# The last FFN tile's two quantising ranges taken one after the other instead of step by step together

### Which function is being tuned?

```python
h = layernorm(x) * (1 + cb) + sb
gate = fp4_linear(h, w_gate); y = fp4_linear(h, w_up)
h = silu(gate) * y                       # 1408 columns
x = x + gb * fp4_linear(h, w_down)       # 512 columns

def fp4_quant_dequant(x):                # on both operands of every fp4_linear
    xb = x.reshape(..., 16)              # blocks of 16
    scale = max(max(abs(xb)) / 6.0, 1e-12)
    xn = xb / scale
    q = GRID[searchsorted(MID, abs(xn))] * sign(xn) * scale
```

### What does the change do?

On the last tile alone, ScalarE takes the SiLU of the third chunk before it makes the first range's rounding step. VectorE rounds and scales the first range (1024 columns) before it normalises the rest (384). The DMA transposes go in the order high and low half of the first range, then high and low half of the rest, each with its own semaphore, and the down product multiplies in that order. No instruction is added to the computation or taken out.

```diff
-                    for half, done, loaded in ((0, h_hi_ready, last_hi_loaded), (1, h_lo_ready, last_lo_loaded)):
-                        for n, (c0, c1) in enumerate(H_PARTS):
+                    for n, (c0, c1) in enumerate(H_PARTS):
+                        for half, done in ((0, h_hi_ready), (1, h_lo_ready)):
                             sp.wait_ge(done, LAST + 1 + n)
                             sp.nop(nofuse=True)
                             sp.dma_start(hT[1][:, half, c0 // P:c1 // P, :], h_half[1][:, half, c0:c1],
-                                         transpose=True).then_inc(loaded, 16)
+                                         transpose=True).then_inc(last_loaded[n][half], 16)
...
                     if b == B - 1 and last:
+                        for n in range(2):
+                            silu(i, p, b, n + 1)
                         for n, (c0, c1) in enumerate(H_PARTS):
-                            silu(i, p, b, n + 1)
                             steps_of_h(i, p, n, slice(c0, c1))
-                        for n, (c0, c1) in enumerate(H_PARTS):
                             h_hi(i, p, n, slice(c0, c1))
...
-                    pe.wait_ge(last_hi_loaded, 16 * len(H_PARTS))
                     pe.wait_ge(gated_ready, LAST - 1)
-                    for k in range(KF):
-                        for wt in (wd_hi, wd_lo):
-                            pe.matmul(d_bank[1][:, :], hT[1][:, 0, k, :], wt[:, k, :],
-                                      start=(k == 0 and wt is wd_hi), stop=False)
-                    pe.wait_ge(last_lo_loaded, 16 * len(H_PARTS))
-                    for k in range(KF):
-                        last = pe.matmul(d_bank[1][:, :], hT[1][:, 1, k, :], wd_hi[:, k, :],
-                                         start=False, stop=(k == KF - 1))
+                    for n, (c0, c1) in enumerate(H_PARTS):
+                        pe.wait_ge(last_loaded[n][0], 16)
+                        for k in range(c0 // P, c1 // P):
+                            for wt in (wd_hi, wd_lo):
+                                pe.matmul(d_bank[1][:, :], hT[1][:, 0, k, :], wt[:, k, :],
+                                          start=(k == 0 and wt is wd_hi), stop=False)
+                        pe.wait_ge(last_loaded[n][1], 16)
+                        for k in range(c0 // P, c1 // P):
+                            last = pe.matmul(d_bank[1][:, :], hT[1][:, 1, k, :], wd_hi[:, k, :],
+                                             start=False, stop=(k == KF - 1))
                     last.then_inc(down_ready, 1)
...
-                    at = [(n, slice(c0, c1)) for n, (c0, c1) in enumerate(H_PARTS)]
-                    for n, cut in at:
-                        hidden(LAST, 1, B - 1, n + 1)
-                        h_max(LAST, 1, n, cut)
-                        h_scale(LAST, 1, n, cut)
-                        h_recip(LAST, 1, n, cut)
-                        if cut.stop == F:
-                            h_largest(LAST, 1, n)
-                            h_power(LAST, 1)
-                        h_y(LAST, 1, n, cut)
-                    for n, cut in at:
-                        h_magic(LAST, 1, n, cut)
-                        h_round(LAST, 1, n, cut)
-                    for n, cut in at:
-                        h_quantised(LAST, 1, n, cut)
+                    first, rest = [slice(c0, c1) for c0, c1 in H_PARTS]
+                    hidden(LAST, 1, B - 1, 1)
+                    h_max(LAST, 1, 0, first)
+                    h_scale(LAST, 1, 0, first)
+                    h_recip(LAST, 1, 0, first)
+                    h_y(LAST, 1, 0, first)
+                    hidden(LAST, 1, B - 1, 2)
+                    h_max(LAST, 1, 1, rest)
+                    h_scale(LAST, 1, 1, rest)
+                    h_largest(LAST, 1, 1)
+                    h_power(LAST, 1)
+                    h_magic(LAST, 1, 0, first)
+                    h_round(LAST, 1, 0, first)
+                    h_quantised(LAST, 1, 0, first)
+                    h_recip(LAST, 1, 1, rest)
+                    h_y(LAST, 1, 1, rest)
                     gate_out(LAST - 2, 1, B - 1)
-                    for n, cut in at:
-                        h_lo(LAST, 1, n, cut)
+                    h_lo(LAST, 1, 0, first)
+                    h_magic(LAST, 1, 1, rest)
+                    h_round(LAST, 1, 1, rest)
+                    h_quantised(LAST, 1, 1, rest)
+                    h_lo(LAST, 1, 1, rest)
```

More of the change, by code:

```diff
@@ L334, in adaln_block_kernel @@
         hT_hi_loaded, hT_lo_loaded = ([sem(f"hT_{n}_loaded{p}") for p in range(2)] for n in ("hi", "lo"))
-        last_hi_loaded, last_lo_loaded, last_x2_ready = sem("last_hi_loaded"), sem("last_lo_loaded"), sem("last_x2_ready")
+        last_loaded, last_x2_ready = [[sem(f"last_{h}_loaded{n}") for h in ("hi", "lo")] for n in range(2)], sem("last_x2_ready")
         f_bn_ready, f_mv_ready, f_var_ready = sem("f_bn_ready"), sem("f_mv_ready"), sem("f_var_ready")
```

### What does the profiler show before the change?

The page is one execution under the profiler, slowest core; times in us unless marked ns, Lnnn a source line. Parts: engine busy times, 40 slices in busy tenths (PEclk is TensorE's granted clock), DMA queues, the critical chain, the costliest instruction groups (busy, mean ns, idle before and its releaser), DMA issues.

```text
span 1965.3 us, 27185 instructions
## 1 busy us (share of the span) xinstructions
PE 1937.0 (99%) x9403; PEld 927.9 (47%) x9403; DVE 1688.0 (86%) x2106; ACT 629.8 (32%) x885; POOL 1200.1 (61%) x1072
## 2 busy tenths in 40 slices
PE   7999999999999999999999999999999999999998
PEld 3444444444444444444444444444444444444443
DVE  7786867676869999999999999999999999999985
ACT  4333433433423323233233232323323222332321
POOL 1554765546535776677677667667767766766731
PEclk9999999999999999999999999999999999999999
DMA  8866676657552433433433443343343333334232
GB/s 291 271 182 139 174 169 156 166 152 189 138 116 75 103 73 84 96 72 77 97 78 72 91 90 73 83 99 73 75 96 81 72 89 91 72 80 100 67 75 63
DMA packets 421251, 218.22 MB, mean 111 GB/s; under 512 B 359858, under 2 KB 359870, under 8 KB 421188
## 3 DMA queue, kind: packets, MB, share of 16 engines
q1 hardware_dynamic: 421188, 217.39, 45.2%
HBM read 95.43 MB, written 33.57 MB: 66 GB/s over the span
## 4 chain that ended last, share of the span: by engine, by line
PE 89%; DVE 4%; DMA 2%; POOL 1%; issue 1%; SPq 1%; ACT 1%; DVEq 0%; POOLq 0%
PE bank L1067 44%; PE bank L986 20%; PE bank L1087 15%; PE bank L1091 7%; PE bank L1011 1%; SPq L398 1%; DMA arena<-in_L_attn_x_dram 1%; DVE arena L1291 0%; DVE arena L1162 0%; DVE bn L1151 0%; PE bank L925 0%; PE bank L1102 0%; DMA arena<-in_L_ffn_w_up_dram 0%; POOL arena L568 0%; DMA arena<-arena 0%
## 5 line engine op out<-in xcount | busy, mean ns | idle before, releaser
L1067 PE MATMUL bank<-wgu_hi,arena 128*128 128x512 f16 (+1 forms) x3072 | 870.5, 362 | 2.0 <-DVE arena L1400 2.0
L1067 PE MATMUL bank<-wgu_lo,arena 128*128 128x512 f16 (+1 forms) x1536 | 555.8, 362 | 0.0
L986 PE MATMUL bank<-arena,wq_hi 128*128 128x512 f16 x1536 | 456.9, 379 | 3.4 <-DMA arena<-arena 2.3
L1067 PEld LDWEIGHTS bank<-wgu_hi,arena 128*128 128x128 f16 x3072 | 300.9, 98 | 311.0 <-issue 4.0
L986 PE MATMUL bank<-arena,wq_lo 128*128 128x512 f16 x768 | 291.1, 379 | 0.0
L1087 PE MATMUL bank<-wd_hi,arena 128*128 128x512 f16 x693 | 262.6, 379 | 0.0
L1087 PE MATMUL bank<-wd_lo,arena 128*128 128x512 f16 x693 | 262.6, 379 | 0.0
L986 PEld LDWEIGHTS bank<-arena,wq_hi 128*128 128x128 f16 x1536 | 149.9, 98 | 178.2 <-DMA arena<-arena 2.8
L1067 PEld LDWEIGHTS bank<-wgu_lo,arena 128*128 128x128 f16 x1536 | 150.4, 98 | 154.0 <-issue 0.6
L1400 DVE SCALAR_TENSOR_TENSOR arena<-bank,small,arena 128x512 f32<-128x512 f32 (+1 forms) x192 | 134.1, 700 | 88.6 <-PE bank L1067 82.6
L663 POOL TENSOR_TENSOR arena<-arena 128x512 f32<-128x512 f32 x63 | 153.2, 2432 | 92.4 <-DVE arena L1475 92.4
(11 more groups left out here) (162 smaller groups left out, 2748.2 us busy)
## 6 DMA issues: line engine op xcount, KB each, us to landing
arena<-in_L_attn_x_dram SPq DMA_DIRECT2D x32, 1024.0 KB, 5.9
arena<-x_scratch SPq DMA_DIRECT2D x128, 256.0 KB, 3.2
x_scratch<-arena SPq DMA_DIRECT2D x16, 1024.0 KB, 4.4
out_dram<-arena SPq DMA_DIRECT2D x64, 256.0 KB, 3.1
arena<-in_L_wmod_dram SPq DMA_DIRECT2D x6, 1024.0 KB, 14.2
arena<-arena SPq DMA_TRANSPOSE x258, 3.5
wgu_hi<-in_L_ffn_w_gate_dram SPq DMA_DIRECT2D x1, 2816.0 KB, 12.1
wgu_lo<-in_L_ffn_w_up_dram SPq DMA_DIRECT2D x1, 2816.0 KB, 19.0
```

The lines of the kernel that those rows point to most:

```text
L986: last = pe.matmul(dst[m % 2][:, :].rearrange("p (j t) -> p j t", j=NJ), w[:, k, at], uT[p][:, half, :, k, :], start=(n == 0), stop=(n == ...
L1067: last = pe.matmul(dst[n][:, 0:w], xT[p][:, half, k, :], wt[:, k, cut], start=(m == 0), stop=(m == 3 * KD - 1))
```

### What were the times without the change?

| what | value |
|---|---|
| median of 3 runs | 1967.26 us (1966.83 to 1967.97) |
| the profiled execution | 1967.09 us, span 1965.3 us |
| TensorE busy over the span | 99% (1937.0 us) |
| TensorE busy, 1945 to 1950 us | 2.45 of 5.00 us |
| TensorE busy, 1950 to 1955 us | 3.08 of 5.00 us, granted clock 0.71 |
| granted clock, 1940 to 1950 us | 1.00 |
| granted clock, 1952.5 to 1955.5 us | 0.50 |
| chain that ended last, by engine | PE 89%, DVE 4%, DMA 2%, the rest under 2% each |

### What was predicted before the run?

TensorE was taken to bound nearly the whole span, with the last tile's chain setting the end. An earlier start of 3.6 us plus 1.9 from the clock, 5.5, less 0.2 for slips, gave 1962.0 us, range 1960.6 to 1964.3.

### What happened to the run time?

The kernel needs nearly the same time, 0.22% less.

| | before | with the change |
|---|---|---|
| median | 1967.35 us (1965.3 to 1968.73, 20 runs) | 1962.95 us (1960.67 to 1967.15, 20 runs) |
| ratio to before | 1 | 0.9978, 95% interval 0.9971 to 0.9985 |
| span of the profiled execution | 1965.3 us | 1959.8 us |

The kernel became about 4.4 us faster; by the interval of the ratio it is 3.0 to 5.7 us. Single runs of one kernel lie up to 6.5 us apart, more than what most parts of this change are worth, so the parts are read from traces, one of each kernel.

A forecast was written before the change was run, and what follows sets the result against it.

The forecast's parts named there:

- The earlier start: Ahead of the last tile's down product: idle 1.59, normalising about 0.5 and rounding 1.05 us leave; product starts 3.6 us sooner.
- The clock: In the last down product: TensorE's clock stays up, so 22 matmuls take 4.7 us instead of 6.61, worth 1.9 us.
- The step that missed: Last tile's transposes: later pieces land before their matmuls, near 1950.0, 1951.8 and 1953.3; residual just in time, by 1955.5.
- The rest's high half: Third transpose of the last tile: expected to land near 1951.8 us, ahead of its matmuls.
- The residual: Its load, issued behind the last tile's transposes, should land just in time, by 1955.5 us.
- slips: Allowance of 0.2 us taken off the 5.5 us gain for small slips.
- The side that was feared: Last tile: transposes land later, clock drops, residual comes after the product; whole gain lost, 1968.0 us; no separate chance given.

### Why was the prediction right, and which terms of it were off?

Times here are in us. "Tail" is the time from the end of the second-last tile's down product to the end of the span, 17.85 before and 12.98 with the change. Each tail is read from one trace of its kernel; the ratios are to the kernel before, from medians of 10 to 20 runs of the kernel in question.

**The main cause.** The last tile's down product started 0.89 behind the product ahead of it instead of 4.47, which is 3.58, and the clock stayed at 1.00 (2.4 GHz) where it had fallen to 0.50 (1.2 GHz), which is 1.7. From that came off 0.26 for a residual that arrived late and 0.16 for a transpose that did. The sum is 4.86, the tails differ by 4.87, and the medians by 4.4, with a ratio of 0.9978 (0.9971 to 0.9985).

**The earlier start: right.** The prediction summed what left the first range's way (1.59 of VectorE's idle time, 0.5 of normalising, 1.05 of rounding, 3.1 in all) and forecast a start 3.6 sooner. The other 0.5 is that the product no longer waits for the rest's high half, which is in the forecast's landing time without being named. Measured is 3.58. Counted from the second-last product's end, the first transpose went out 3.01 sooner, as a new wait of 0.29 on GpSimd took some back, and the product started 3.24 behind it instead of 3.81.

Half of the 3.58 is the third SiLU's place: moved alone in the old kernel it shortened the gap by 1.67, and taken back out of the whole change it cost 1.79. The other half needs both orders at once, VectorE's and that of turning and multiplying, which the prediction did not ask. With ScalarE and VectorE in the changed order but the turning and the product as before, TensorE still waited for the rest's high half, now later: gap 4.69, tail 19.23, ratio 1.0004 (0.9995 to 1.0014). With only the turning and the product in the changed order, the first range was computed no earlier: gap 4.05, tail 18.51, ratio 1.0000 (0.9990 to 1.0010). Of these two tails 1.1 and 1.0 is the product's, which had 13 slow matmuls instead of the 8 of before; without that they would be about 18.1 and 17.5, an estimate. Even so neither comes near the 12.98 of both together.

**The clock: the mechanism was right, the size 1.9 against 1.7.** Filling the old gap with 20 matmuls that nobody reads left the start of the last product where it was, and its first 22 matmuls took 4.92 instead of 6.61 (tail 16.12, ratio 0.9983, 0.9974 to 0.9993). The DMA engines were as busy in that stretch as before (shares of 0.97 and 0.95), so the slow pace was the clock's. The prediction set 6.61, which runs to the end of the last of the 22 matmuls, against 22 times 0.215, 4.7, which leaves out that the last one runs on for its own length; with that they take 4.92, and the clock's share is 1.7. The Trainium skill, in "TensorE: Matmul & The Clock Gate", section "What's actually happening", names two states of the array's clock, 1.2 and 2.4 GHz; the windows here agree, with 0.50 and 1.00, and means between them only where a window holds a change. It also says that the number of slow matmuls at a kernel's start differs from run to run of one kernel; no run here shows that for a gap in its middle, as each kernel has one trace. The five kernels whose clock fell had 8 or 13 slow matmuls, so what the clock costs is 1.7 with 8 and 2.7 to 2.8 with 13 (products of 8.99, and of 10.01 and 10.12, against 7.30 with the gap filled). That the clock stays up in every execution of the changed kernel is not shown either.

**Which of the pieces buys the clock.** Without the third SiLU ahead, the rest of the change left a gap of 2.68, the clock fell, and the tail was 16.06. So by the traces the SiLU's place is worth 3.1 of the 4.87: 1.79 in the gap and 1.53 through the clock, less 0.24, as the residual was then not late. Moved alone in the old kernel, it brought 1.65, all as time, since a gap of 2.80 was still long enough for the clock to fall. Without the changed turning the gap was 4.69. The SiLU ahead and the changed turning with VectorE's old order were not run together; by the two alone (1.67 and 0.42 off 4.47) the gap would be about 2.4, an estimate, and whether the clock falls there is open.

**The step that missed: that the rest's pieces land ahead of their matmuls and the residual just in time.** The rest's high half was forecast to land near 1951.8, and its matmuls began at 1953.04, which held the product up by 0.16. The forecast counted on the trace before, which reaches this tile 0.63 later, so the miss is 1.9. Two reasons are seen. The transpose went out at 1949.13 and took 3.9 to land, which is 1953.0; the longest landing before was 3.3, so that is 0.6. The other is on VectorE: the rounding of the rest's 384 columns took 1.50 instead of 0.56, which is 0.94. It started at 1946.40, while GpSimd's addition ran from 1945.91 to 1947.49, and ended 0.41 behind it. Of the eight kernels traced, in the four with VectorE's changed order the two met and the rounding took 1.50 each time; in the four with the old order they did not meet, and it took 0.56. By the Trainium skill, "SBUF — State Buffer", section "SBUF: two separate sides", VectorE and GpSimd share one pair of ports, the one that starts first holds it for its whole instruction, and an operation of VectorE with two inputs in SBUF is blocked while a GpSimd instruction that reads SBUF holds it; the trace agrees, with the 0.41. The trace of the kernel before has the same on its full tiles of 1408 columns: this rounding took 1.61 at 1906.46 and at 1927.84, beside no GpSimd instruction, and 2.28 at 1801.43, where a GpSimd multiplication had run since 1801.17 and ended at 1802.23. No run took the GpSimd addition away, so the cause is argued from the traces, not shown by a run. The remaining 0.3 or so of the 1.9 is open.

The residual was forecast by 1955.5, which is 1954.9 in the changed trace. Its load stands behind all four transposes. The third went out late, and the fourth also took 2.18 to issue, against 1.2 for the others, so the load went out at 1953.25 and landed at 1956.26, and the last addition waited 0.34 for it. In one trace of the changed kernel with this load issued ahead of the rest's transposes, it was in time: the piece behind the product fell from 4.65 to 4.41, and the tail to 12.70.

**The sum.** Forecast were 3.6 and 1.9, less 0.2 for slips, 5.3 in all and 1962.0; measured were 4.87 in the tail and 4.4 in the medians, and 1962.95, inside the range of 1960.6 to 1964.3. The slips were 0.42 instead of 0.2, and the clock 0.2 less. What is left between 4.87 and 4.4 is within the runs' spread. The side that was feared, a fallen clock and a late residual that eat the whole gain, had the late residual right in kind, but at 0.26 it was small.

### What carries over to other kernels?

When TensorE stands idle ahead of the last product, its start is set by the chain that feeds it. Splitting a tile there paid only when every engine on the chain, the transposes and the consumer followed the same split; here VectorE's order without the transposes', or theirs without VectorE's, brought nothing that the runs could tell. Count the clock into such a gap: here a gain that left a gap of 2.7 us or more was worth no more than its own length, and the one that closed it to about 1 us brought 1.7 us extra. When a chain is pulled forward, look at what runs beside it at its new place (here a GpSimd addition) and at what is queued behind it (here a residual load).

### What was not expected of the hardware?

After gaps of 2.80 and 2.68 us the clock did not fall in the gap: five and two matmuls ran at 0.215 us from start to start, then some eight at 0.43. After gaps of 0.89 and 1.02 us it stayed at 1.00. The slow stretch had 8 matmuls after gaps of 4.47, 2.80 and 2.68 us and 13 after 4.69 and 4.05 us, so its length does not follow the gap's; with one trace of each kernel, how much of that is chance stays open. The last of four transposes in a row took 2.18 us to issue in the changed kernel, 1.96 us with the residual's load moved ahead and 1.80 us with the third SiLU put back, and 1.2 us in the kernel before; why is open.
